# Attention in pair layout: two 64-row products side by side, remainders taken out of PSUM, weights of the FFN no longer split

## The edit

The two heads of a pair now lie on partitions 0 to 63 and 64 to 127 of one operand, as the projection leaves them. Every score product has 64 rows, and the products of the two heads are issued one behind the other into different banks. The stacked operands and the DMA copies between partition halves are gone; the shift comes in by a product of its own. ScalarE writes the rounded part of keys and queries straight from PSUM, and VectorE takes the remainder straight from PSUM (`keys_lo`, `queries_lo`). ScalarE makes the rounded exponent of two heads in one 1024-element instruction; of the four 512-element remainders of a pair GpSimd takes three and VectorE one. `phi` and `plo` are double-buffered, `p32` is not. The copy of the turned attention moves from ScalarE to VectorE. The value tiles go from ahead of the loop into steps 0 to 4, except two. FFN weights are not split: one check of their low 16 bits on VectorE (steps 6 to 8, four parts) chooses between products with them as they are and fp32 products, and the copy labelled fp32r is made by DMA. Pair 0's projection weights come as a small DMA of their own, x lies contiguous for each partition, and the projections for the hidden state start in step 6.

The diff, cut to its core; lines of the functions before are above and left out here:

```diff
+                sp.dma_start(x[:], a["x"]).then_inc(s["x_in"], 16)
+                sp.dma_start(w0[:], a["w0"]).then_inc(s["w0_in"], 16)
                 sp.dma_start(wv[:], a["wv"]).then_inc(s["wv_in"], 16)
+                sp.dma_start(wqk[:, 1, :], a["wk"]).then_inc(s["wk_in"], 16)
+                sp.dma_start(wqk[:, 0, :], a["wq"]).then_inc(s["wq_in"], 16)
+                sp.wait_ge(s["wv_in"], 16)
+                for n, (first, end) in enumerate(LOW_PARTS):
+                    sp.dma_start(wf[:, first:end, :], a["wf"][:, first:end, :]).then_inc(ffn_in[n], 16)
+                sp.dma_start(w1m[:], a["w1m"]).then_inc(s["mlp_in"], 16)
+                sp.dma_start(w2m[:], a["w2m"]).then_inc(s["mlp_in"], 16)
+                sp.dma_start(wo[:], a["wo"]).then_inc(s["wo_in"], 16)
+                for n, (first, end) in enumerate(LOW_PARTS):
+                    sp.wait_ge(ffn_in[n], 16)
+                    sp.dma_start(wfr[:, first:end, :].bitcast(F32), wf[:, first:end, :]).then_inc(s["ffn_rounded"], 16)
...
+                def score_maxima(j, t):
                     u = j % SLOTS
+                    if t == 0:
+                        pe.wait_ge(s["k1_made"], j + 1)
+                        pe.wait_ge(s["q1_made"], j + 1)
+                        pe.wait_ge(s["fixed_made"], 1)
+                        if j:
+                            pe.wait_ge(s["shift_made"], j)
+                    else:
+                        pe.wait_ge(s["max_made"], 2 * j + 1)
+                    for h in A_B:
+                        ins = pe.matmul(ps[:, SC + h, :], q1[HEAD[h], u, tile(t)], k1[HEAD[h], u, :], start=True, stop=t > 0)
+                    if t == 0:
+                        for h in A_B:
+                            ins = pe.matmul(ps[:, SC + h, S - 2:S], fixed[HEAD[h], MASK_L], fixed[HEAD[h], MASK_R],
                                             start=False, stop=True)
                     ins.then_inc(s["sc_out"], 1)
                 def turn_maxima(j):
+                    if j == 0:
+                        pe.wait_ge(s["negp_in"], 16)
                     pe.wait_ge(s["max_made"], 2 * j + 2)
+                    pe.transpose(ps[:, SC, 0:P], negp[:], ident[:]).then_inc(s["max_turned"], 1)
+                def shifted(j, c):
                     u = j % SLOTS
+                    if c == 0:
+                        pe.wait_ge(s["k2_made"], j + 1)
+                        pe.wait_ge(s["q2_made"], j + 1)
+                        pe.wait_ge(s["shift_made"], j + 1)
+                    for h in A_B:
+                        wait_st_bank(pe, "s", 4 * j + 2 * c + h)
                     for t in range(2):
+                        kt = 2 * c + t
+                        parts = [(k1, q1), (k2, q1), (k1, q2)]
+                        for n, (w, m) in enumerate(parts):
+                            for h in A_B:
+                                bank = st_bank("s", 4 * j + 2 * c + h)
+                                pe.matmul(ps[:, bank, t * OWN_TOKENS:(t + 1) * OWN_TOKENS], w[HEAD[h], u, tile(kt)],
+                                          m[HEAD[h], u, :], start=n == 0, stop=False)
+                        for h in A_B:
+                            bank = st_bank("s", 4 * j + 2 * c + h)
+                            ins = pe.matmul(ps[:, bank, t * OWN_TOKENS:(t + 1) * OWN_TOKENS],
+                                            fixed[HEAD[h], LAST_KEYS if kt == KT - 1 else OTHER_KEYS], shift[j % 2][HEAD[h], :],
+                                            start=False, stop=True)
                     ins.then_inc(s["st_out"], 1)
+                def values(j, c):
+                    if j == 0 and c == 0:
                         pe.wait_ge(s["ones_set"], 1)
+                    pe.wait_ge(s["v_lo"], V_NEEDED[j >= PAIRS // 2][c])
+                    if j and c == 0:
                         pe.wait_ge(s["norm_made"], j)
+                    pe.wait_ge(s["plo_made"], 3 * j + 1 + 2 * c)
+                    pe.wait_ge(s["plo_made_dve"], j + 1)
+                    for h in A_B:
+                        for q in range(QT):
+                            dst = pv[:, h, q, :]
+                            for t in range(2):
+                                v = val[:, 2 * c + t, 2 * j + h, :]
+                                at = slice(t * OWN_TOKENS + q * P, t * OWN_TOKENS + q * P + P)
+                                high, low = phi[j % 2][:, c, h, at], plo[j % 2][:, c, h, at]
+                                pe.matmul(dst, high, v[:, 0:V1], start=c == 0 and h == 0 and q == 0 and t == 0, stop=False,
+                                          skip_group_check=True)
+                                pe.matmul(dst[:, 0:HD], high, v[:, V_LO:VW], start=False, stop=False, skip_group_check=True)
+                                ins = pe.matmul(dst, low, v[:, 0:V1], start=False, stop=c == 1 and t == 1,
+                                                skip_group_check=True)
                     ins.then_inc(s["pv_out"], 1)
...
+                value_tile(0)
+                score_maxima(0, 0)
+                value_tile(1)
+                score_maxima(0, 1)
                 keys(1)
                 queries(1)
                 turn_maxima(0)
                 for i in STEPS:
+                    if is_pair(i + 1) and i > 0:
+                        score_maxima(i + 1, 0)
+                    if is_pair(i):
+                        shifted(i, 0)
+                    if i == 0:
+                        value_tile(2)
+                        keys(2)
+                        queries(2)
+                        score_maxima(1, 0)
                     if is_pair(i - 1):
                         values(i - 1, 0)
+                    if i in PROJECTED and PROJECTED[i][0]:
+                        project(PROJECTED[i][0])
+                    if is_pair(i + 1):
+                        score_maxima(i + 1, 1)
+                    if is_pair(i - 2):
+                        turn_att(i - 2)
+                    if is_pair(i):
+                        shifted(i, 1)
                     if i == PAIRS:
+                        turn_identity(FILL_PRODUCTS, SC + 1)
+                    for n in V_IN_STEP[i]:
+                        value_tile(n)
+                    if is_pair(i - 1):
+                        values(i - 1, 1)
+                    if is_pair(i + 1):
+                        turn_maxima(i + 1)
                     if is_pair(i + 3):
                         keys(i + 3)
                         queries(i + 3)
+                    if i in PROJECTED:
+                        project(PROJECTED[i][1])
                     if i == PAIRS:
                         turn_identity(FILL_PRODUCTS)
+                turn_att(PAIRS - 1)
...
+                def exp(j, c, h):
+                    n = 4 * j + 2 * c + h
+                    act.wait_ge(s["st_out"], 2 * j + c + 1)
+                    if j:
+                        if (c, h) == (0, 1):
+                            act.wait_ge(s["plo_made_dve"], j)
+                        else:
+                            act.wait_ge(s["plo_made"], 3 * (j - 1) + c + max(c + h, 1))
+                    act.activation(p32[:, c, h, :], ps[:, st_bank("s", n), :], ACT.Exp, scale=1.0 / ROOT)\
+                       .then_inc(s["exp_made"], 1)
+                def phi_part(j, c):
+                    if j >= 2:
+                        act.wait_ge(s["pv_out"], 2 * (j - 2) + c + 1)
+                    act.wait_ge(s["exp_made"], 4 * j + 2 * c + 2)
+                    act.activation(phi[j % 2][:, c, :, :], p32[:, c, :, :], ACT.Copy).then_inc(s["phi_made"], 1)
...
+                def p_lo(j, c, h):
+                    if j >= 2 and h == 0:
+                        pool.wait_ge(s["pv_out"], 2 * (j - 2) + c + 1)
+                    pool.wait_ge(s["phi_made"], 2 * j + c + 1)
+                    pool.tensor_tensor(plo[j % 2][:, c, h, :], p32[:, c, h, :], phi[j % 2][:, c, h, :], ALU.subtract)\
+                        .then_inc(s["plo_made"], 1)
+                for j in range(PAIRS):
+                    for c in range(2):
+                        for h in A_B:
+                            if (c, h) != (0, 1):
+                                p_lo(j, c, h)
...
+                def keys_lo(j):
+                    dve.wait_ge(s["k1_made"], j + 1)
                     if j >= SLOTS:
+                        dve.wait_ge(s["st_out"], 2 * (j - SLOTS) + 2)
+                    dve.scalar_tensor_tensor(k2[:, j % SLOTS, :], ps[:, KB, :], col("bk", j), k1[:, j % SLOTS, :].bitcast(F32),
+                                             ALU.add, ALU.subtract).then_inc(s["k2_made"], 1)
+                def queries_lo(j):
+                    dve.wait_ge(s["q1_made"], j + 1)
+                    dve.scalar_tensor_tensor(q2[:, j % SLOTS, :], ps[:, QB, 0:OWN_TOKENS], col("bq", j),
+                                             q1[:, j % SLOTS, :].bitcast(F32), ALU.add, ALU.subtract).then_inc(s["q2_made"], 1)
+                def maxima(j, t):
```

(143 more changed lines are left out.)

469 lines of the change are left out of this document (124 added, 345 removed).

## What the kernel has to compute

```python
x = L0_attn_x                                   # (4, 512, 128)
x = x + _layernorm(attn(_layernorm(x)))         # 16 heads of 64, 512 keys
x = x + _layernorm(ffn(_layernorm(x)))
# attn
q, k, v = (_ln(x, s, b) @ W + bias, split in 16 heads of 64)
scores = einsum('bhqd,bhkd->bhqk', q, k) / sqrt(128) + mask   # mask: -999 at query 0, last key
p = softmax(scores);  att = p @ v;  h = att @ Wo + bo + x
m = gelu(_ln(h) @ W1 + b1) @ W2 + b2;  return m + h
# ffn, with ternary weights (-1, 0, 1)
h = silu(x @ w1 * s1) * (x @ w2 * s2)
h = gelu(h @ h1 * s);  h = gelu(h @ h2 * s);  return h @ w3 * s
```

## Baseline

| what | us |
|---|---|
| median of 3 runs | 147.35 (146.81 to 147.59) |
| the profiled execution's own time; its span (slowest core) | 146.59; 144.8 |
| busy in the span: TensorE, VectorE, ScalarE, GpSimd | 112.6, 105.9, 76.4, 74.3 |
| chain of waits by engine: VectorE, TensorE, DMA, ScalarE | 41%, 30%, 8%, 8% |
| the value weights land (a DMA of 512 KB, on the chain) | 14.1 |
| maxima of pairs 2 and 3 are turned (one step apart) | 50.5, 58.7 |
| pair 7 turned: last step with maxima ends | 91.7 |
| att of the last pair is turned; hidden state written (`hid`) | 108.6; 110.5 |
| window 58 to 67 us: TensorE, VectorE, ScalarE, GpSimd busy | 8.01, 8.08, 6.29, 6.47 of 9 |

### One profiled run, no edit

The page is one execution under the profiler, slowest core; times in us unless marked ns, Lnnn a source line. Parts: engine busy times, 40 slices in busy tenths (PEclk is TensorE's granted clock), DMA queues, the critical chain, the costliest instruction groups (busy, mean ns, idle before and its releaser), DMA issues.

```text
span 144.8 us, 2576 instructions; the slowest of 8 cores (142.9 to 144.8 us)
## 1 busy us (share of the span) xinstructions
PE 112.6 (78%) x931; PEld 86.7 (60%) x931; DVE 105.9 (73%) x196; ACT 76.4 (53%) x139; POOL 74.3 (51%) x70
## 2 busy tenths in 40 slices
PE   0973399668799988979887996749969899989900
PEld 0972244325667867757675875639956454789800
DVE  0571759986969899898989979486578856477760
ACT  2023757317593776759484697882915260554400
POOL 0183205082675949396693988492792313054410
PEclk9999658999999999999999999995999999999965
DMA  4999898040403725364462620000000000000001
GB/s 111 212 142 232 304 200 202 18 109 1 111 3 91 139 66 134 87 138 120 106 148 70 121 71 0 5 0 0 7 0 0 0 0 7 0 0 0 0 5 43
DMA packets 7441, 10.86 MB, mean 75 GB/s; under 512 B 1121, under 2 KB 3970, under 8 KB 7426
## 3 DMA queue, kind: packets, MB, share of 16 engines
q1 hardware_dynamic: 6992, 10.37, 29.1%
q10 hardware_dynamic: 434, 0.29, 2.4%
HBM read 6.19 MB, written 0.13 MB: 44 GB/s over the span
## 4 chain that ended last, share of the span: by engine, by line
DVE 41%; PE 30%; DMA 8%; ACT 8%; issue 6%; POOL 1%; SPq 1%; POOLq 1%; DVEq 0%
DVE plo L908 18%; DMA wv<-in_wv 8%; PE ps L279 7%; DVE neg L878 7%; DVE k1s L869 4%; PE ps L414 4%; ACT wfh L638 3%; DVE q2s L874 3%; PE ps L318 3%; DVE val L901 2%; PE ps L379 2%; PE ps L529 2%; PE ps L515 2%; PE ps L381 1%; PE ps L380 1%
## 5 line engine op out<-in xcount | busy, mean ns | idle before, releaser
L764 POOL TENSOR_TENSOR k2s<-k,k1s 64x512 fp32r<-64x512 f32 x14 | 19.5, 1395 | 20.7 <-DVE q2s L874 20.1
L908 DVE TENSOR_TENSOR plo<-p,phi 128x512 f16<-128x512 f32 x24 | 27.4, 1169 | 3.7 <-ACT phi L625 3.5
L618 ACT ACTIVATE p<-ps 128x512 f32<-128x512 f32 x32 | 17.5, 597 | 14.8 <-PE ps L279 14.5
L878 DVE TENSOR_REDUCE neg<-ps 128x2 f32<-128x1024 f32 x16 | 19.5, 1218 | 2.0 <-PE ps L332 1.7
L379 PE MATMUL ps<-val,phi 128*128 128x65 f16 x128 | 13.9, 196 | 7.9 <-DVE plo L908 7.1
L332 PE MATMUL ps<-k2s,q2s 128*128 128x512 f32 x32 | 16.4, 512 | 3.5 <-DVE neg L878 3.4
L379 PEld LDWEIGHTS ps<-val,phi 128*128 128x128 f16 x128 | 11.9, 98 | 11.2 <-DVE plo L908 7.9
L747 POOL TENSOR_TENSOR wfl<-wf,wfh 128x512 fp32r<-128x512 f32 x11 | 15.5, 1439 | 6.1 <-ACT wfh L638 6.1
L625 ACT ACTIVATE phi<-p 128x512 f16<-128x512 f32 x32 | 18.5, 634 | 0.0
L279 PE MATMUL ps<-q2s,k2s 128*128 128x256 f32 x64 | 17.4, 303 | 0.8 <-DVE val L901 0.8
L410 PE MATMUL ps<-ident 128*128 128x128 f32 x88 | 14.0, 317 | 3.6 <-DMA ident<-in_ident 3.6
(11 more groups left out here) (154 smaller groups left out, 240.7 us busy)
## 6 DMA issues: line engine op xcount, KB each, us to landing
wf<-in_wf SPq DMA_DIRECT2D x11, 256.0 KB, 4.6
k2s<-k1s SPq DMA_DIRECT2D x16, 128.0 KB, 2.3
q2s<-q2s SPq DMA_DIRECT2D x16, 64.0 KB, 2.1
k1s<-k_rows SPq DMA_DIRECT2D x2, 384.0 KB, 5.1
wqk<-in_wk SPq DMA_DIRECT2D x1, 512.0 KB, 6.2
wqk<-in_wq SPq DMA_DIRECT2D x1, 512.0 KB, 10.3
wv<-in_wv SPq DMA_DIRECT2D x1, 512.0 KB, 11.9
wo<-in_wo SPq DMA_DIRECT2D x1, 512.0 KB, 4.7
```

Source lines behind the costliest of these rows:

```text
L618: act.activation(p32[h][:, 2 * c:2 * c + 2, :].rearrange("p t n -> p (t n)"), ps[:, n % ST_BANKS, :], ACT.Exp, scale=1.0 / ROOT).then_inc( ...
L764: pool.tensor_tensor(k2[u][h][OWN[h], :], k32[v][OWN[h], :], k1[u][h][OWN[h], :].bitcast(F32), ALU.subtract).then_inc(s["k_lo"], 1)
L878: dve.tensor_reduce(neg[j % 2][:, h * QT:(h + 1) * QT], ps[:, SC:SC + QT, :], AX, ALU.max, negate=True)\
L908: dve.tensor_tensor(plo[h][:, part, :], p32[h][:, part, :], phi[h][:, part, :], ALU.subtract)\
```

## A guess before measuring

VectorE was taken to bound the middle of the attention. Loop start near 21 us, pair 7's shift at 79, last pair ending at 90 and 35 us after gave a time near 127.5; 3.5 us for waits made 131 us (124 to 140).

## Measured

Faster: a run takes 12.0% less time than it did.

The kernel takes 129.9 us, the median of 10 runs (128.47 to 130.33), against 147.4 us before (10 runs, 146.7 to 148.96): a ratio of 0.8801, 95% interval 0.8763 to 0.8838. The profiled execution took 130.64 us, a little above the others, with a span of 128.9 us on its slowest core (3); a later run tests TensorE's clock as the reason for its length.

What follows compares the result with a forecast made beforehand.

Steps and rivals of the forecast that it cites:

- The main cause: Middle of the attention: VectorE bounds the kernel at 8.3 us a step; the change leaves it 6.0 us of work.
- The start: Ahead of the loop: first shifted product near 21 us instead of 38.66, with only two value tiles left there.
- The overlap of the score products: TensorE's 32 score products a step: 1.9 us if 64-row products of different heads overlap, otherwise 3.8 us and near 139.
- The sum: Whole kernel, stages added before the allowance for waits: a span near 125 us, a time near 127.5 us.
- VectorE's step without a tile: Attention loop: 6.0 us of VectorE work, 0.4 us of gaps and 0.6 us waiting for the first maxima product: 7.0 us.
- A value tile in a step: Steps 0 to 4 carry value tiles, at 0.7 us each; four steps of 7.75 us.
- The check of low bits in a step: Steps 6 and 7: the check adds about 1.7 us, making one step 8.7 us before pair 7's shift.
- The first step of the pipeline: Step 0, behind the first shifted product: a long step of 11 us, putting pair 1's shift near 32 us.
- the last 3.5 us: Added to the whole time for waits between engines that run in order, with one p32 buffer: 3.5 us.
- The end: After pair 7's shift: last pair 11 us instead of 17, without FFN weight splitting; the rest keeps its 35 us.
- The way to a slower kernel: Without overlap, exponent, remainder and single p32 tie engines to 11 us a step: near 149.5 us; chance of slower 0.05.

## Looking back

### Why the prediction was right, and which steps missed

The forecast was 131 us (124 to 140) for a measured 129.9 us, from 147.4 us. The main cause stands as forecast: VectorE bounded the attention, and it lost work. In the pair layout VectorE no longer casts keys and queries into stacked operands, and GpSimd no longer makes their remainders, so GpSimd can take three of a pair's four exponent remainders. With two of those three put back on VectorE, and nothing else changed, the kernel took 136.97 us: 6.4 to 7.1 of the 17.5 us gained. A step fell from 8.3 us to 6.7 us, or 8.1 us with a value tile; with all value tiles ahead of the loop, as before the change, the six steps from pair 1's shift to pair 7's took 42.0 instead of 49.3 us. That the number came so near is in part luck, as steps missed in both directions.

- **The start.** I put the first shifted product at 21 us instead of 38.7; it came at 20.9. Part of this was an order: with the value weights loaded last and their maximum taken ahead of the keys' input, as before, the kernel took 134.3 us, 4.4 us more. The rest of what fell away there (copies by DMA, casts) was not put back in a run.
- **The overlap of the score products.** The sum took 64-row products of the two heads as overlapping, with a time near 139 us if not. They do: one began every 0.06 us. With the heads' products issued apart, half of them still overlapped, the others stood 0.12 us apart, and the kernel took 137.6 us. So the overlap is what makes twice as many products affordable. The 139 us for no overlap at all was not tested, and by this run it would be more.
- **VectorE's step without a tile.** Forecast 7.0 us, measured 6.7. One term in it was wrong: I put VectorE's remainder at 0.9 us, with less GpSimd beside it, and it took 1.21 us, since a GpSimd remainder still stands beside it.
- **A value tile in a step: missed.** I charged 0.7 us, the VectorE instruction alone. It costs 1.4 us, as VectorE, which works in order, also waits for ScalarE's half of it, 0.67 us, ahead of the shift that the next step needs. So three steps took 8.1 instead of 7.75 us; the fourth took 7.4. With all tiles ahead of the loop the steps took 6.7 us, but the loop began later by about as much, and the kernel's 127.56 us came from slowest cores that fell less behind the others.
- **The check of low bits in a step: missed.** I put that step at 8.7 us, and it took 7.3: VectorE does spend 1.74 us on the check, but no keys and queries are left to make there, 1.2 us of its work.
- **The first step of the pipeline and the last 3.5 us: near in size by luck, wrong in cause.** I added 3.5 us for waits between engines and the single exponent buffer, to a sum with a span near 125 us. ScalarE, which would wait for that buffer, was idle 21.6 us ahead of its exponents, 21.5 of them for TensorE's score products. The slowest core's was 128.9 us. Pair 1's shift came there at 35.1 instead of 32 us, because of TensorE's clock: between the shifts of pairs 0 and 1 it was granted 0.67 (1.2 GHz for most of the stretch, 2.4 GHz for the rest), and 1.00 on a core of 124.2 us; the same instructions took 14.9 and 11.5 us. With TensorE's waits there filled by products with the identity, all cores kept 1.00 and the kernel took 125.5 us. So the sum without the addition, 127.5 us, was itself 2 us high for an undisturbed clock.
- **The end.** I put the last pair, from its shift to its turned attention, at 11 us instead of 17, gave the FFN weights' splitting as the reason, and kept 35 us for what follows. The last pair took 11.9 us; what follows takes 36.2 us before the change, not 35, and 36.1 us after. So the end was 2 us too short, half of it a misreading. The reason was at best a part: with the splitting put back on ScalarE and GpSimd, though behind the rounded exponents and not ahead of some of them as before, the kernel took 132.3 us, and the part up to the hidden state, 18.8 us before and 13.5 us after, grew only to 14.1 us. With two remainders put back on VectorE it grew to 15.0 us. In the kernel before TensorE was also granted 0.50 for about three us there, and eight score products took 1.88 instead of 1.04 us. What the other 3 us or so of this part came from was not taken apart.
- **The way to a slower kernel**, a ring of buffers at 11 us a step, did not appear; with half of the products no longer overlapping a step took 9.1 us.

These single effects overlap and don't add up to the 17.5 us. By stage, on the slowest cores, the change won 7.3 us up to pair 1's shift, 3.6 us in the six steps after it, in which four value tiles now stand, and 5.3 us from there to the hidden state.

### What to carry to other kernels

Count the work of the engine that fills the step, and then walk its order: an instruction that waits for another engine ahead of the one that the next step needs costs its wait too. A value tile of 0.75 us cost 1.4 us here. Spreading such work through the loop then gains nothing over doing it ahead, where it cost as much. Twice as many products took no longer here, one every 0.06 instead of 0.12 us, with the halves on different rows of the array and issued alternately. When a predicted sum comes near, compare it stage by stage: here misses of both signs cancelled. When cores differ in time with the same program, compare their granted clock stretch by stretch before blaming queues; filling TensorE's waits where the pipeline starts was worth 4.4 us here.

### What the runs showed of the hardware that I had not expected

- VectorE's fp16 remainder of 128x512 takes 0.64 to 0.68 us while GpSimd idles, and 1.21 us beside a GpSimd remainder, ending 0.54 us after it. Before the change its mean was 1.11 us: moving work to GpSimd taxes what stays.
- In the same execution, cores with the same program were granted 0.67 and 1.00 in the same stretch, and ended at 128.9 and 124.2 us.
- Where the eight products of one head were issued ahead of the eight of the other, the middle eight of the sixteen still began within 0.47 us and the outer ones 0.12 us apart: issue by head took a part of the overlap away, not all of it.
